# Score products over 65 rows in a decoder layer with two batches to a core

## The edit

The first batch's score products contract over 65 rows (0 to 64, the last of them zero). The second batch's stacked rows begin at row 65 in place of 64, so that row 64 stays zero for both. In steps 1 to 8, right behind the step's `scores`, TensorE also runs 1 to 3 products of constants (bf16, 128x128 by 128x512), 18 in all, which write a bank that no transposed score uses before step 9.

```diff
-STACK_END = (P // NB, P)
+STACK_AT = (0, P // NB + 1)
+STACK_END = (P // NB + 1, P)
...
+RAMP_WARM = {1: 2, 2: 2, 3: 2, 4: 1, 5: 3, 6: 3, 7: 3, 8: 2}
...
-                row = P // NB * b + MAX_ROW
+                row = STACK_AT[b] + MAX_ROW
...
-                rows_ = slice(P // NB * b + r, P // NB * (b + 1), STEP)
+                rows_ = slice(STACK_AT[b] + r, STACK_AT[b] + P // NB - 1, STEP)
...
-                row = P // NB * b + MAX_ROW
+                row = STACK_AT[b] + MAX_ROW
...
-            def keep_warm(n):
+            def keep_warm(n, bank_):
                 for _ in range(n):
-                    t_.matmul(pv_ps[:].rearrange("p a b -> p (a b)"), nc.const_aps.tensor(1.0, [P, P], BF16),
+                    t_.matmul(bank_[:].rearrange("p a b -> p (a b)"), nc.const_aps.tensor(1.0, [P, P], BF16),
                               nc.const_aps.tensor(1.0, [P, 2 * S], BF16), start=True, stop=True)
...
-            keep_warm(WARM)
+            keep_warm(WARM, pv_ps)
             for name, b, piece in BEFORE:
                 prologue(name, b, piece)
             for step in range(STEPS):
                 if step < HEADS:
                     scores(step)
+                if step in RAMP_WARM:
+                    keep_warm(RAMP_WARM[step], scoresT_ps[1])
                 if 0 <= step - LAG < HEADS:
                     scoresT(step - LAG)
```

## The program it belongs to

```python
x = x + self_attention(layernorm(x))
q = rope(split_heads(layernorm(x) @ wq.T))    # 16 heads of 16 dims
k = rope(split_heads(ctx @ wk.T))
scores = einsum("bhqd,bhkd->bhqk", q, k) / sqrt(16)
scores = where(mask == 0, -1e9, scores)
x = x + join_heads(softmax(scores) @ v) @ wo.T
x = x + experts(layernorm(x))                 # two of 8 experts by gate
```

## Baseline

| | |
|---|---|
| median of 3 runs | 149.13 us (148.31 to 150.31) |
| time of the profiled execution | 149.51 us |
| its span on the slowest core | 147.4 us (the other cores from 143.7) |
| TensorE busy | 129.8 us, 88% |
| VectorE busy | 88.1 us, 60% |
| ScalarE busy | 69.2 us, 47% |
| GpSimd busy | 48.1 us, 33% |
| TensorE busy in the 17 products of constants at the start | 5.7 us |
| mean granted TensorE clock of the core | 0.849 |
| first and last product of `scores` | 33.2 and 97.0 us |

### One profiled run, no edit

One profiled execution on the slowest core, in us unless ns is written; L12 is line 12 of the kernel. 1 busy time (PEld: TensorE's weight loads), 2 busy tenths in 40 slices (PEclk: granted clock), 3 DMA queues, 4 the chain that ended last, 5 costly groups with the idle time before them and its releaser, 6 DMA issues.

```text
span 147.4 us, 2385 instructions; the slowest of 8 cores (143.7 to 147.4 us)
## 1 busy us (share of the span) xinstructions
PE 129.8 (88%) x751; PEld 96.6 (66%) x751; DVE 88.1 (60%) x387; ACT 69.2 (47%) x141; POOL 48.1 (33%) x75
## 2 busy tenths in 40 slices
PE   7749995999539799999999999898898599799992
PEld 2248883887326566556455576684578499799992
DVE  5657988568990719425144245947536837754962
ACT  3013912571141245626347256859747366228830
POOL 8648347641460406400000500003824244730000
PEclk9999999999975869555555557999999969999999
DMA  4899913444003004040260002100021000000202
GB/s 88 202 305 316 265 42 103 111 111 107 0 0 85 28 6 109 0 107 1 75 175 0 1 4 89 54 3 6 0 100 42 0 0 4 0 0 0 75 1 71
DMA packets 8011, 9.90 MB, mean 67 GB/s; under 512 B 1152, under 2 KB 6496, under 8 KB 8000
## 3 DMA queue, kind: packets, MB, share of 16 engines
q1 hardware_dynamic: 7728, 9.49, 22.7%
q10 hardware_dynamic: 272, 0.26, 1.0%
HBM read 6.02 MB, written 0.52 MB: 44 GB/s over the span
## 4 chain that ended last, share of the span: by engine, by line
PE 29%; issue 24%; DVE 24%; POOL 4%; DMA 3%; DVEq 0%; POOLq 0%
DVE scores_ps L1003 6%; PE work_ps L1206 5%; DVE maxima L1003 3%; PE scores_ps L1386 3%; PE scoresT_ps L1239 3%; DMA raw_experts<-in_w 3%; PE scoresT_ps L1206 3%; PE scoresT_ps L1386 2%; DVE kept L1053 2%; POOL qstack L551 2%; PE work_ps L1231 1%; PE scores_ps L1402 1%; PE scores_ps L1206 1%; PE pv_ps L1206 1%; DVE rows L1013 1%
## 5 line engine op out<-in xcount | busy, mean ns | idle before, releaser
L1003 DVE CUSTOM_DVE_ANT_0 scores_ps<-scores_ps,maskN 128x256 f32<-128x256 f32 x64 | 25.6, 449 | 25.9 <-issue 25.9
L722 ACT ACTIVATE probs<-scoresT_ps 128x512 f32<-128x512 f32 x32 | 18.8, 594 | 20.3 <-PE scoresT_ps L1427 10.4
L1423 PE MATMUL scoresT_ps<-qstack,kstack 64*128 64x256 f32 (+1 forms) x64 | 21.9, 403 | 0.9 <-ACT scoresT_ps L726 0.9
L1402 PE MATMUL scores_ps<-kstack,qstack 64*128 64x256 f32 (+1 forms) x64 | 19.3, 397 | 2.7 <-DVE maxima L1003 2.6
L1402 PEld LDWEIGHTS scores_ps<-kstack,qstack 64*128 64x128 f32 (+1 forms) x64 | 12.7, 248 | 10.6 <-issue 7.1
L1423 PEld LDWEIGHTS scoresT_ps<-qstack,kstack 64*128 64x128 f32 (+1 forms) x64 | 14.0, 241 | 5.6 <-issue 2.2
L527 POOL TENSOR_TENSOR rs<-var,power_c 128x2 f32<-128x2 f32 x6 | 4.2, 701 | 28.5 <-DVE var L877 28.5
L551 POOL TENSOR_TENSOR w1s_lo<-raw_experts,w1s_hi 128x1024 fp32r<-128x1024 f32 x2 | 4.7, 2357 | 22.0 <-ACT w1s_hi L707 19.5
L1442 PE MATMUL pv_ps<-probs,vals 128*32 128x256 f32 x128 | 11.5, 491 | 0.0
L1427 PE MATMUL scoresT_ps<-maskT,ident_b 128*128 128x256 bf16 x34 | 11.0, 332 | 0.0
L726 ACT CAST scoresT_ps<-maskT 128x512 f32<-128x512 bf16 x15 | 8.8, 589 | 0.5
(11 more groups left out here) (260 smaller groups left out, 308.1 us busy)
## 6 DMA issues: line engine op xcount, KB each, us to landing
raw_experts<-in_w SPq DMA_DIRECT2D x4, 512.0 KB, 4.0
kstack<-krope SPq DMA_DIRECT2D x12, 128.0 KB, 2.4
weight<-in_weights SPq DMA_DIRECT2D x5, 256.0 KB, 7.8
qstack<-probs SPq DMA_DIRECT2D x6, 128.0 KB, 2.5
qstack<-qrope SPq DMA_DIRECT2D x6, 128.0 KB, 2.4
xr<-in_x SPq DMA_DIRECT2D x2, 256.0 KB, 6.7
ctx<-in_ctxT SPq DMA_DIRECT2D x2, 256.0 KB, 8.1
out_dram<-xr SPq DMA_DIRECT2D x4, 128.0 KB, 1.7
```

The source lines that it names most:

```text
L722: a.activation(probs[:, i % NPROBS], scoresT_ps[i % 2][:], ACT.Exp, scale=INV_SQRT_DK).then_inc(probs_ready, 1)
L1003: last = v.tensor_tensor_reduce(ps, ps, maskN[:, t], 1.0, LOWEST, ALU.add, ALU.max, maxima[:, b, t, h:h + 1])
L1402: last = t_.matmul(scores_ps[i % 2][:, t], qstack[0:STACK_END[b], b, h, t * P:(t + 1) * P], kstack[0:STACK_END[b], h, :], start=True, stop ...
L1423: last = t_.matmul(scoresT_ps[i % 2][:, t], kstack[0:STACK_END[b], h, t * P:(t + 1) * P], qstack[0:STACK_END[b], b, h, :], start=not seede ...
```

## Expected

TensorE alone, at a clock of 0.50, was taken to bound the kernel from 60.3 to 89.5 us. 149.1 - 11.7 (that stretch) - 2.5 (47.3 to 60.3 us) + 1.5 (fillers) = 136.4 us; forecast 136.5, range 132 to 142.

## Measured

Run time went down by 7.2%.

The changed kernel takes 138.82 us (median of 4, 137.93 to 145.45), the kernel before 149.06 us: a ratio of 0.928, with an interval of 0.907 to 0.949.

A forecast was written before the change was run, and what follows sets the result against it.

The forecast's parts named there:

- The cause: From 60.3 to 89.5 us, products over 64 rows hold TensorE's clock at 0.50; the change removes them all.
- The main term: From 60.3 to 89.5 us: the stretch takes 17.5 us in place of 29.2, a gain of 11.7 us.
- the steady clock: From 60.3 to 89.5 us: at the high clock TensorE's 29.2 us would become about 15.
- hidden waits: From 60.3 to 89.5 us: waits hidden today, with ScalarE's own 15.5 us, stand beside TensorE; no separate size given.
- the first steps: From 47.3 to 60.3 us, at 0.76: a steady clock gives back some 2.5 us; later fillers cost 1.5 us.
- the experts' loads would not follow: Behind the sped-up stretches: everything starts earlier, but experts' loads and GpSimd's splitting may not follow fully; no size given.

## Review

### Why the prediction was right, and where it missed

**The cause was right.** The prediction said that the first batch's score products over 64 rows hold TensorE's clock at 1.2 GHz while TensorE alone bounds the kernel, and that contracting over 65 rows lets it rise. With 65 rows and without the fillers (the 18 products of constants) the kernel took 139.91 us, 0.926 of the kernel before; with the fillers and 64 rows it took 148.88 us, 0.997. So the 65th row is the main cause of the whole gain (149.06 to 138.82 us). It adds no columns to any product: from the second batch's queries to the sum behind the first batch's cross-attention the same 238 products took 37.26 us at a mean granted clock of 0.82, in place of 47.53 us at 0.64. No number of rows between 65 and 128 was run, so whether it is the row itself or a step between 64 and 65 stays open.

**The time was close, partly by luck.** 136.5 us was forecast, with 132 to 142 as the range, and 138.82 us measured. The main term fell 3.5 us short of its forecast in the traces, and 2.4 us that the prediction did not have came in at the end of the kernel.

**Missed: the steady clock.** The forecast for the stretch from 60.3 to 89.5 us, 17.5 us in place of 29.2, took the high clock to last throughout. It did not: in the changed kernel's trace the clock is 0.50 again from 60 to about 73 us, with TensorE busy in 4.82 of 5 us at 65 us. Between the same two score products (60.24 to 90.48 us before, 59.47 to 81.54 us after) the time went from 30.24 to 22.07 us, so this term gained 8.2 us in place of 11.7. The size for a steady clock was about right. With all 128 rows contracted and one load of expert weights issued earlier, four cores stayed at 1.00 through the stretch, and from the first to the fourth group of products with the values they took 15.9 to 16.0 us. The kernel before took 26.1 to 26.4 us for that, the changed kernel 18.0 to 19.0; the forecast's 17.5 in 29.2 would make it 15.8, an estimate from these numbers.

The clock fell behind waits of TensorE for VectorE and ScalarE (3.68 of 5 us busy from 55 us on), and products over 65 rows were slow to bring it back. The waits alone do not explain it. In the kernel before the clock fell at 59 us with TensorE busy in 4.90 of the 5 us from 55 us on. With 128 rows TensorE was busy in only 3.54 of those 5 us and 2.34 of the next, and on the slowest core the clock stayed at 1.00 from 55 to 75 us.

The Trainium skill, TensorE: Matmul & The Clock Gate, section "What's actually happening", says that the clock is set by how busy the engine has been recently. The fall behind the waits agrees. Busy time alone is not the whole of it in this case: the kernel before had TensorE busy in 29.18 of 29.2 us and was granted 0.50, so by these runs the rows that a product contracts count as well.

**Missed: which waits a steady clock would uncover.** The prediction set ScalarE's busy time beside TensorE's and added a lump for hidden waits. The largest that came up were waits for DMAs. With 128 rows the clock was high and the kernel still took 139.87 us, since ScalarE waited 3.3 us for a load of expert weights, TensorE 3.6 us for ScalarE behind it, and 2.7 us for the second batch's queries. With that one load issued two groups earlier the 128-row kernel took 136.57 us. The same move in the 65-row kernel gave 138.26 us, nothing that can be told from 138.82: there the low clock hides the load.

**Came out: the first steps.** The prediction let a steady clock give back 2.5 us from 47.3 to 60.3 us and charged the fillers 1.5 us there, a net gain of 1 us. Between the same score products the stretch went from 12.93 to 11.70 us, at a mean clock of 0.93 in place of 0.76. What the fillers cost by themselves is too small to tell: with 64 rows they changed the whole kernel's time by 0.3%, within its uncertainty.

**Not foreseen: the tail.** The prediction feared that the experts' loads would not follow. Behind the sum of the first batch's cross-attention the changed kernel took 45.51 us against 47.88, with the clock at 1.00 against 0.96. The traces of the other cores show what this is. In the kernel before, five of eight cores had the clock at 0.50 for 3.5 us between 114 and 120.5 us and took 47.4 to 47.9 us there; the three others took 45.4 to 45.9. In the changed kernel one core had such a fall, at 105 to 109 us, and took 47.6 us, the others 45.4 to 46.3. So it is one fall of the clock that the one profiled core had and the other had not. With fillers and 64 rows two of eight cores had it, and whether the change makes it rarer is not shown.

### What to carry to other kernels

A matmul engine that is always busy and still granted half its clock is worth a look at the rows its products contract: here one zero row, from 64 to 65, brought 7%, and 18 dense constant products ahead of them did not. Before crediting a faster stretch in full, look for what it will overtake: a load that lands in time at the slow pace becomes the next bound at the fast one. Then moving the load pays (139.87 to 136.57 us), and where the pace is still slow it does not (138.82 to 138.26 us).

### What the runs showed of the hardware

- How long the granted clock was at 0.50 once it had fallen at 56 to 62 us, on the eight cores of one launch each, read in steps of 0.5 us:

| rows of the first batch's products | fillers | low clock |
|---|---|---|
| 64 | none | 30.5 to 31 us on all eight |
| 64 | 18 | 30.5 to 31 us on all eight |
| 65 | none | 10 to 10.5 us on six, 3.5 us on two |
| 65 | 18 | 13.5 to 14 us on seven, 10 us on one |
| 128 | 18 | no fall there; from 64 us on 3.5 to 7 us on three |

- So 65 rows are more than 64 to the clock, but in these runs not as good as 128. Products over 64 rows do not hold it down everywhere: from 47 to 60 us, with more products over 128 rows between them, the slowest core of the kernel before was back at 1.00 twice (50 to 52 and 56 to 58 us). In its long stretch at 0.50 products over 128 rows ran as well.
- The clock often fell behind waits, but not behind every one. On the slowest core with 128 rows a wait of 3.6 us in TensorE was followed by 0.69 in the next 5 us, and with a load of expert weights issued earlier one of 2.7 us by 0.66. The same wait of 2.7 us was followed by no fall on nine of the 16 cores of these two launches.
- The fillers lifted the clock only for a while. The first fall, at 39 to 49 us, lasted 6.5 to 7 us on all 16 cores without fillers, with 64 or 65 rows; with them it was gone or 3 to 3.5 us long on 12 of 16. But with 65 rows the fall behind it lasted longer, as the table shows. Why was not tried; the times do not differ.
